# Order of the weight splits in the first half of a shared expert, and a later clearing of semaphores

**Profile.** How to read it: one execution, slowest core, us unless ns; L and a number is a source line. 1 busy time by engine, 2 the same in 40 slices (tenths; PEclk the granted TensorE clock), 3 DMA queues, 4 the chain that set the end, 5 groups by cost and what they waited for, 6 DMA issues and landing times. The chain is left out here.

```text
span 1855.8 us, 26470 instructions
## 1 busy us (share of the span) xinstructions
PE 1613.3 (87%) x8793; PEld 1179.6 (64%) x8794; DVE 1186.8 (64%) x2041; ACT 853.0 (46%) x1670; POOL 1007.5 (54%) x660
## 2 busy tenths in 40 slices
PE   6996888898899898688478888799999999898895
PEld 5775544444444444245456666699999999776674
DVE  7876887787677775076654444645555454368887
ACT  5663345565555556434222221466666666432222
POOL 2432156757847948543457100576767677365652
PEclk9998889999999999888588888999999999999998
DMA  4545421151140000242111112577777767254451
GB/s 173 181 152 168 99 49 44 25 127 30 31 101 24 15 21 7 72 129 90 58 41 35 34 34 76 186 239 245 228 242 227 253 228 241 98 176 142 141 155 46
DMA packets 140070, 216.43 MB, mean 117 GB/s; under 512 B 13832, under 2 KB 77576, under 8 KB 139976
## 3 DMA queue, kind: packets, MB, share of 16 engines
q1 hardware_dynamic: 118808, 159.23, 29.4%
q0 software_dynamic: 12288, 33.60, 5.6%
q10 hardware_dynamic: 8896, 22.62, 3.2%
HBM read 168.68 MB, written 46.74 MB: 116 GB/s over the span
## 5 line engine op out<-in xcount | busy, mean ns | idle before, releaser
L745 ACT ACTIVATE probs<-ring 128x512 f32<-128x512 f32 (+3 forms) x640 | 304.1, 540 | 258.9 <-PE ring L693 248.8
L784 DVE TENSOR_REDUCE tops<-ring 128x1 f32<-128x512 f32 (+3 forms) x640 | 348.2, 602 | 105.8 <-PE ring L677 103.8
L656 POOL TENSOR_TENSOR sums<-sums,probs 128x2048 f32<-128x2048 f32 (+3 forms) x91 | 345.9, 3802 | 39.8 <-ACT probs L745 29.0
L693 PE MATMUL ring<-q_stack,k_stack 114*128 114x512 f32 (+1 forms) x480 | 182.8, 400 | 14.8 <-DVE tops L784 9.0
L677 PE MATMUL ring<-k_stack,q_stack 112*128 112x512 f32 (+2 forms) x480 | 175.4, 389 | 17.6 <-DVE tops L784 15.8
L693 PEld LDWEIGHTS ring<-q_stack,k_stack 114*128 114x128 f32 x480 | 90.3, 192 | 125.5 <-ACT probs L745 50.5
L704 PE MATMUL pv<-probs,v 128*32 128x512 f32 (+3 forms) x1280 | 156.6, 562 | 3.8 <-ACT probs L745 3.3
L1551 PE MATMUL e_gu<-e_xgT,e_wg 128*128 128x256 f32 (+1 forms) x1152 | 152.1, 281 | 6.3 <-POOL e_wu L1516 6.3
L1516 POOL TENSOR_TENSOR e_wu<-e_wu_raw,e_wu 128x704 fp32r<-128x704 f32 x64 | 108.0, 1708 | 90.6 <-ACT e_wu L1593 90.5
L1551 PE MATMUL e_gu<-e_xgT,e_wu 128*128 128x256 f32 (+1 forms) x1152 | 150.4, 280 | 0.0
L1551 PEld LDWEIGHTS e_gu<-e_xgT,e_wg 128*128 128x128 f32 (+1 forms) x1152 | 144.5, 181 | 9.3 <-issue 6.5
(11 more groups left out here) (207 smaller groups left out, 3072.0 us busy)
## 6 DMA issues: line engine op xcount, KB each, us to landing
e_wg_raw<-in_w_gate SPq DMA_DIRECT2D x32, 704.0 KB, 4.4
e_wu_raw<-in_w_up SPq DMA_DIRECT2D x32, 704.0 KB, 5.8
y_scratch<-e_y ACTq DMA_DIRECT2D x32, 512.0 KB, 6.2
e_wd_raw<-in_w_down SPq DMA_DIRECT2D x31, 512.0 KB, 4.9
k_stack<-k_scratch SPq DMA_DIRECT2D x42, 256.0 KB
q_stack<-q_scratch SPq DMA_DIRECT2D x36, 256.0 KB, 4.8
q_scratch<-a_hilo SPq DMA_DIRECT2D x32, 256.0 KB, 2.4
k_scratch<-a_hilo SPq DMA_DIRECT2D x32, 256.0 KB, 2.4
```

Source lines behind the costliest of these rows:

```text
L656: pool.tensor_tensor(sums[:, :, q0:QC], so_far[:, :, q0:QC], probs[s % PROBS][:, :, q0:QC], ALU.add)\
L693: pe.matmul(out[:, q0:QC], kst[g % 2][kt // QT][0:S_ROWS, j, kt % QT * P:(kt % QT + 1) * P], qst[qc][0:S_ROWS, j, q0:QC], start=True, stop ...
L745: act.activation(probs[s % PROBS][:, j, q0:QC], ring[bank_of["scores", s, j]][:, q0:QC], ACT.Exp, scale=scale).then_inc(exp_done, 1)
L784: dve.tensor_reduce(tops[:, blocks[b][0] % 2, qt, j, kc:kc + 1], ring[bank_of["max", n]][:, 0:w], AX.X, ALU.max).then_inc(max_done, 1)
```

**Starting point.**

| | before |
|---|---|
| time, median of 3 | 1865.35 us (1862.18 to 1865.67) |
| the profiled execution's own time | 1857.58 us |
| its span | 1855.8 us |
| mean granted clock of TensorE | 0.933 |
| TensorE (matmul) busy | 1613.3 us (87%) |
| VectorE busy | 1186.8 us (64%) |
| ScalarE busy | 853.0 us (46%) |
| GpSimd busy | 1007.5 us (54%) |

**Reference program.**

```python
x = x + layernorm(attention(layernorm(x)))
h = layernorm(x); xf = w_norm * h * rsqrt(mean(h * h) + eps)
probs = softmax(xf @ w_router); w_topk, sel = top_k(probs, 4)
routed = sum over the chosen experts of w_topk * (silu(g) * u) @ w_down[e]   # g, u = xf @ w_gate[e], xf @ w_up[e]
sh = silu(xf @ sw_gate) * (xf @ sw_up) @ sw_down      # 512 x 1408, 512 x 1408, 1408 x 512
sh = sigmoid(xf @ w_shared_gate) * sh
out = x + layernorm(h + routed + sh)
```

**Change tried.** VectorE's split of the next tile's gate and up weights stood behind the accumulation of the first chunk; it now stands at the beginning of the tile, ahead of `hidden_full` for the second chunk. The split of the down weights stays where it was. GpSimd clears the semaphores of the three earlier stages when its scatters have landed, ahead of the signal `all_scattered`, and no longer ahead of the first scatter. `finish_tokens` is unchanged.

```diff
             for n in range(SCATTERS):
                 pool.wait_ge(ids_in[n], 16 * (NT * K // SCATTERS))
+            for stage in done_with:
+                stage.clear()
             pool.sem_inc(all_scattered, 1)
...
             def tile(f, b, last=False):
                 for c in range(NC):
                     following = (f, c + 1) if c < NC - 1 else None if last else (f + 1, 0)
+                    if c == 0 and not last:
+                        split_weights(1 - b, f + 1, slice(0, 2))
                     if following:
                         hidden_full(*following)
                     accumulate(f, c, range(0, QT // 2))
                     if following:
                         hidden_lo(*following)
                     accumulate(f, c, range(QT // 2, QT))
-                    if not last:
-                        split_weights(1 - b, f + 1, slice(2 * c, 2 + c))
+                    if c == 1 and not last:
+                        split_weights(1 - b, f + 1, slice(2, 3))
...
-            attention_signals.clear()
-            norm_signals.clear()
-            route_signals.clear()
-            shared_expert(nc, Signals(nc), *shared_weights, raw, split, gp, up, ids_dram, y_dram, xfT, places,
+            shared_expert(nc, Signals(nc), (attention_signals, norm_signals, route_signals), *shared_weights, raw, split, gp, up, ids_dram, y_dram, xfT, places,
                           shared_gate, acc, tables, tokens_dram, ids, first["ids"], first["xg"])
```

More of the change, by code:

```diff
@@ L1227, in shared_tile, with shared_expert @@
             sw_up.rearrange("(k p) f -> p k f", p=P)[:, :, ds(col, P)], sw_down[ds(col, P), :])
-def shared_expert(nc, signals, sw_gate, sw_up, sw_down, raw, first_split, gp, up, ids_dram, y_dram, xfT, places,
+def shared_expert(nc, signals, done_with, sw_gate, sw_up, sw_down, raw, first_split, gp, up, ids_dram, y_dram, xfT, places,
                   shared_gate, acc, tables, tokens_dram, ids, ids_first, xg_first):
```

**After the run.** Run time went down by 2.7%.

The kernel after the change takes 1812.72 us (median of 4, 1808.44 to 1815.66), the kernel before 1863.76 us (median of 4, 1861.41 to 1865.67): 51.0 us less, a ratio of 0.9725 with a 95% interval of 0.9701 to 0.9749. The profiled execution took 1808.44 us.

A forecast was written before the change was run, and what follows sets the result against it. The prediction took TensorE to set the pace where the change acts. Gains of 31.9 us of waits and 15.2 + 1.5 us of clock, 48.6 us together, gave a forecast of 1817 us, range 1809 to 1831.

The forecast's parts named there:

- TensorE is held only by the order of VectorE's work: Ahead of each next tile's gate and up, TensorE waits for VectorE's late split; ten waits vanish, no new one.
- The waits' own size, 31.9 us: TensorE's waits for the split up weights, ten times 3.19 us, vanish whole: 31.9 us gained.
- The clock comes back, 15.2 + 1.5 us: Slow matmuls behind TensorE's waits: 15.2 us lost in 971.8 to 1148 us, some 1.5 behind the last wait, won back.
- Clearing the semaphores later is worth nothing: GpSimd's scatters begin sooner, but it waits 101.1 us for the list of slots anyway: no gain either way.
- a sum of 48.6: Total gain forecast: 31.9 us of TensorE's waits, 15.2 and 1.5 us of clock, 48.6 us.
- The route to a slower kernel: Earlier splits delay second chunk's hidden values; TensorE waits 3.8 us per tile, not 3.19: 1871 us; slower by over 0.2%: 0.02.

The follow-up runs named there:

- The kernel with the shorter waits: Against the kernel before: gate and up splits placed between the second chunk's hidden values and the first's last two accumulations, clearing as after; 1842.99 us, ratio 0.9906.

**Why the prediction was right.**

What it said and what came:

- **TensorE is held only by the order of VectorE's work.** It was to lose ten waits of 3.19 us, with no new wait in their place, because VectorE idled at the place to which the splits moved. So it is: the ten waits are gone, no wait over 0.6 us is left in TensorE's stage once it has begun, and VectorE still idles for 2.61 us behind the moved splits. The order of VectorE's splits is the main cause, and the whole gain: moved alone, with the semaphores cleared where they were, they brought the kernel from 1862.84 to 1810.35 us, 52.5 us less; with both moves it took 1812.72.
- **The waits' own size, 31.9 us, was too small.** This is the term that was mis-sized: the prediction priced each wait at the idle time in the list, 3.19 us. A tile (one round of 128 hidden channels) at the full clock took 20.13 us before and 16.68 after, 3.45 us per wait and 34.5 in all. The idle time beside a row begins at the end of the last matmul; a gate group of twelve matmuls lasts 2.96 us by the profile, yet the next group begins 2.80 us after its start when nothing is waited for. This overlap of neighbours is lost too at a wait, and the list of waits does not count it; the distance from start to start of equal work does.
- **The clock comes back, 15.2 + 1.5 us.** The prediction took the slow matmuls behind the waits, groups of twelve at 4.61 or 5.48 us in place of 3.06, for a price of the waits, and their loss as won back. The granted clock went from 0.89 to 1.00 in the tiles, and the loss, tile by tile, had been 16.7 us. That TensorE's idleness was the cause rested on their place alone when it was predicted. Filling the waits of the kernel before with matmuls of no use, with the weights as late as before, showed it: 1845.25 us against 1862.84, 17.6 us less, granted clock 1.00, and no slow group behind any of the ten waits. The Trainium skill describes the like in "TensorE: Matmul & The Clock Gate", section "HAM oscillation — how this bites in real kernels": in a kernel that waits for transfers between its bursts of matmuls, the clock is throttled again in the wait, and the next burst starts slowly. The traces here agree as far as that such waits cost clock, 5.48 us for twelve matmuls behind a wait and 2.96 without one; but not every wait did, as behind two of the ten equal ones the group took 3.06 or 3.07 us.
- **Clearing the semaphores later is worth nothing.** Moved alone it gave 1864.21 us against 1862.84, a ratio of 1.0013 (1.0002 to 1.0024): nothing won, and by the interval 0.4 to 4.5 us lost, for a reason that is open. GpSimd starts 5.65 us sooner and then only waits longer, 109.0 us in place of 101.1, for the list of slots, which is loaded when the last tile's weights have been asked for.
- **The sum.** Predicted 1817 us, measured 1812.72: 51.0 us gained against a sum of 48.6. Another 1.6 us lie in the start of the sum, 1865.35 us for the kernel before, whose median with a fourth execution is 1863.76. In the traces the stage itself gave 52.1 us: 34.5 of waits, 16.7 of clock, and 0.9 of a different clock at its start. That 0.9 us, and the 3 us the other way outside the stage, in work that did not change, are chance and were not forecast. The route to a slower kernel, hidden values held up until TensorE waits for them, did not occur: TensorE's only such wait is the 0.6 us ahead of the very last down projection, which was there before (0.59 us).

**What to carry to other kernels.**

When the busiest engine waits each round for a helper that is idle at another point of the same round, look at the order of the helper's work: what the busy engine needs next should stand ahead of what only tidies up. Price such a wait on TensorE from start to start of equal rounds, and add the slow matmuls behind it; here the clock was a third of the gain (17.6 of 52.5 us). GpSimd, which waits 100 us for something else in this stage anyway, had nothing to give: starting it 5.65 us sooner won nothing.

**What the runs showed of the hardware.**

- Adding matmuls made the kernel faster: 120 matmuls of 128x512 of no use, twelve in each of ten waits, took 17.6 us off, because the clock stayed at its upper level, 2.4 GHz: in the tiles 1.00 was granted, against 0.89.
- Equal waits do not cost equal clock. Of ten waits of 3.19 us, eight were followed by slow matmuls in the trace before, by turns 1.55 and 2.6 us over a full-clock tile, and two cost nothing; of ten waits of 1.87 us, in the one execution that was traced, two cost about 1.55 us each. What parts the waits that cost clock from those that did not, no run shows. The kernel with the shorter waits also spread most from run to run, 1835.87 to 1848.78 us in four, with mean granted clocks of 0.936 to 0.928, while the one with filled waits kept within 3.01 us. A single run of that kernel would have said little.
- A wait of TensorE costs more than its idle time: with 3.19 us of it in the list, a tile was 3.45 us longer.
